# Output of a batch-norm stage: scale on VectorE into z's own place, shift on ScalarE, eight places instead of four

## The diff under test

For each output, VectorE first forms `s_all * a1 + z` in z's own place, and ScalarE then adds `c1` there; before, ScalarE formed `s_all * a1 + c1` in another buffer and VectorE then added z. In the third phase VectorE scales image i+1 at the end of its turn i. The four places of z and the four of the outputs become eight places, each for both; the first two hold their z already from the second phase. A place is loaded again when its output has been stored. In the tail the first image is done in two halves of 512 columns, and `c1` is computed after the first scaling. The statistics chain has a few steps fewer.

```diff
+        z_slot = (zb[:, 1, 0], zb[:, 0, 0], zin[:, 0], zin[:, 1], zin[:, 2], zin[:, 3], zb[:, 0, 1], zb[:, 1, 1])
...
+            def refill(i):
+                r = i % SLOTS
+                eng.wait_ge(out_stored[r], 16 * (i // SLOTS + 1))
+                if i + SLOTS < B:
+                    load_z(B - 1 - (i + SLOTS), r, 0)
+                elif i + SLOTS - B < RINGED:
+                    load_z(ring_images[i + SLOTS - B], r, 1)
...
 # ScalarE
+                def shift_out(i, z):
+                    wait_alone(eng, scaled_ready, first + i + 1)
+                    eng.activation(z, z, ACT.Identity, bias=c1[:, half:half + 1]).then_inc(out_ready, 1)
 
                 def turn_out(i, b, r, n):
-                    wait_alone(eng, out_stored[r], 16 * (first // 4 + n))
-                    eng.activation(tout[:, r], s_all[:, b], ACT.Identity, bias=c1[:, half:half + 1],
-                                   scale=a1[:, half:half + 1]).then_inc(tout_ready, 1)
-                    if half == 0:
-                        copy_first(1, i, plane_banks(4 * (r % 2)))
-                        copy_second(1, i, plane_banks(4 * (r % 2)))
-                        if in_batch(i - 1):
-                            square(1, i - 1, b + 1)
...
+                    if half == 1:
+                        shift_out(i, tail_z(b)[:, r])
+                        return
+                    shift_out(i, z_slot[r])
+                    copy_first(1, i, plane_banks(4 * (r % 2)))
+                    copy_second(1, i, plane_banks(4 * (r % 2)))
+                    if in_batch(i - 1):
+                        square(1, i - 1, b + 1)
...
 # VectorE
-                half_rstd(f)
-                chain(eng.tensor_tensor(a1[:, one], f(3), alpha_g[:, one], ALU.mult))
-                chain(eng.tensor_tensor(f(7), aggr[:, one, 0], a1[:, one], ALU.mult))
-                chain(eng.tensor_tensor(f(8), ch1[:, 1, one], f(7), ALU.subtract))
-                eng.tensor_tensor(c1[:, one], f(8), c0[:, one], ALU.add).then_inc(norm1_ready, 1)
+                chain(eng.tensor_scalar(f(2), f(1), f(1), f(0), ALU.mult, ALU.add))
+                chain(eng.reciprocal(f(3), f(2)))
+                chain(eng.scalar_tensor_tensor(a1[:, one], f(1), alpha_g[:, one], f(3), op0=ALU.mult, op1=ALU.mult))
...
+                def scale_out(b, z, cols):
+                    eng.scalar_tensor_tensor(z[:, cols], s_all[:, b, cols], a1[:, one], z[:, cols], op0=ALU.mult,
+                                             op1=ALU.add).then_inc(scaled_ready, 1)
...
                 def turn_out(i, b, r, n):
-                    if half == 0 and in_batch(i + 2):
-                        wait_alone(eng, conv_done[1], PLANES * (i + 1))
-                        inner_planes(b - 2, (r + 1) % 2)
                     if half == 0:
+                        if in_batch(i + 2):
+                            wait_alone(eng, conv_done[1], PLANES * (i + 1))
+                            inner_planes(b - 2, (r + 1) % 2)
                         add_outer(1, i, b, 4 * (r % 2))
-                    if half == 0 and in_batch(i + 2):
-                        outer_planes(b - 2, (r + 1) % 2)
-                    if half == 0:
+                        if in_batch(i + 2):
+                            outer_planes(b - 2, (r + 1) % 2)
+                        wait_alone(eng, scaled_ready, i + 1)
                         add_second(1, i, b)
-                    wait_alone(eng, tout_ready, first + i + 1)
...
-                    eng.tensor_tensor(tout[:, r], tout[:, r], z, ALU.add).then_inc(out_ready, 1)
+                        if in_batch(i + 1):
+                            scale_first_half(i + 1, b - 1, (r + 1) % SLOTS, n + (r + 1) // SLOTS)
+                        return
```

More of the change, by code:

```diff
@@ L66 @@
 LATE_Y, LATE_X = 3, 17
+SLOTS = 8
 RINGED = B - LATE_Y - LATE_X
@@ L189, in build @@
         w_t = p32[:, 0, 0:C]
+        shift1 = fold[:, 1, :, 4]
         second = p32[:, 1, 0:IC]
@@ L231, in build @@
         zin = xb.ap().rearrange("p a k n -> p (a k) n")
-        tout = zb.ap().rearrange("p a k n -> p (a k) n")
+        z_slot = (zb[:, 1, 0], zb[:, 0, 0], zin[:, 0], zin[:, 1], zin[:, 2], zin[:, 3], zb[:, 0, 1], zb[:, 1, 1])
         psum = ctx.enter_context(nc.psum_tensor("psum", [P, 8, HALF], fp32))
@@ L272, in build @@
         s_ready = [sem(f"s_ready{o}") for o in range(KT)]
-        z_loaded = [sem(f"z_loaded{i}") for i in range(4)]
+        z_loaded = [sem(f"z_loaded{i}") for i in range(SLOTS)]
         late_loaded, late_x_loaded = sem("late_loaded"), [sem(f"late_x_loaded{i}") for i in range(LATE_X)]
-        tout_ready, out_ready = sem("tout_ready"), sem("out_ready")
-        out_stored = [sem(f"out_stored{i}") for i in range(4)]
+        scaled_ready, out_ready = sem("scaled_ready"), sem("out_ready")
+        out_stored, resident_stored = [sem(f"out_stored{i}") for i in range(SLOTS)], sem("resident_stored")
         for e in (nc.sync, nc.scalar, nc.gpsimd, nc.tensor, nc.vector):
@@ L313, in build, with slot_loads, tail_z @@
         resident = list(range(LATE_Y)) + list(range(B - RINGED - 1, LATE_Y - 1, -1))
-        tail = [b for two in zip(ring_images, resident) for b in two] + resident[RINGED:]
+        pieces = [(resident[0], slice(0, HALF)), (resident[0], slice(HALF, N))]
+        pieces += [(b, slice(0, N)) for b in ring_images[0:4] + [
+            b for two in zip(resident[1:], ring_images[4:]) for b in two] + resident[1 + RINGED - 4:]]
         def output_turns(eng, half, emit):
             if half == 0:
-                pairs(eng, 0, B - 1, lambda i, r, n: emit(i, B - 1 - i, r, n), peel_front=4, peel_back=4, unroll=4)
-            else:
-                for i, b in enumerate(tail):
-                    emit(i, b, i % 4, i // 4)
+                pairs(eng, 0, B - 1, lambda i, r, n: emit(i, B - 1 - i, r, n), peel_front=SLOTS, peel_back=SLOTS,
+                      unroll=SLOTS)
+            else:
+                for i, (b, cols) in enumerate(pieces):
+                    emit(i, b, cols, None)
+        def slot_loads(r, n):
+            return 16 * n if r < 2 else 16 * (n + 1)
+        def tail_z(b):
+            if b in ring_images:
+                return z_slot[ring_images.index(b) % SLOTS]
+            return late_y[:, b] if b < LATE_Y else late_x[:, b - LATE_Y]
         @block.sync
@@ L404, in load_z @@
             def load_z(b, r, half):
-                eng.dma_start(zin[:, r], z_dram[b, half]).then_inc(z_loaded[r], 16)
+                eng.dma_start(z_slot[r], z_dram[b, half]).then_inc(z_loaded[r], 16)
+            def refill(i):
[5 more added lines that the diff above has]
+                    load_z(ring_images[i + SLOTS - B], r, 1)
             first_unread = [slot * 2 * N // WORDS for slot in range(LATE_X)]
@@ L418, in _ @@
                     eng.wait_ge(z_ready, 4 * B)
-                    for r in range(4):
+                    for r in range(2, 6):
                         load_z(B - 1 - r, r, 0)
@@ L422, in _ @@
                     eng.wait_ge(words_ready, B)
+                    for r in (6, 7):
+                        load_z(B - 1 - r, r, 0)
                     for i in range(LATE_Y):
@@ L427, in _ @@
                             load_late_x(slot)
[L429 to L432, removed]
-                    if half == 0:
-                        load_z(b - 4 if i + 4 < B else ring_images[r], r, int(i + 4 >= B))
+                if half == 0:
+                    for i, b in enumerate(range(B - 1, -1, -1)):
+                        eng.wait_ge(out_ready, i + 1)
+                        eng.dma_start(out_v[b, 0], z_slot[i % SLOTS]).then_inc(out_stored[i % SLOTS], 16)
+                        if i >= 2:
+                            refill(i - 2)
                         if b - 2 in first_unread:
                             load_late_x(first_unread.index(b - 2))
[L437 to L442, removed]
+                    refill(B - 2)
+                    refill(B - 1)
+                else:
+                    for i, (b, cols) in enumerate(pieces):
+                        eng.wait_ge(out_ready, B + i + 1)
+                        if b in ring_images:
+                            k = ring_images.index(b)
+                            eng.dma_start(out_v[b, 1], tail_z(b)).then_inc(out_stored[k % SLOTS], 16)
+                        else:
+                            eng.dma_start(out_v[b, 1, :, cols], tail_z(b)[:, cols]).then_inc(resident_stored, 16)
+                        if i >= 4 and pieces[i - 2][0] in ring_images[0:RINGED - SLOTS]:
+                            refill(B + ring_images.index(pieces[i - 2][0]))
+            for r in range(SLOTS):
+                eng.wait_ge(out_stored[r], 16 * (B // SLOTS + len(range(r, RINGED, SLOTS))))
+            eng.wait_ge(resident_stored, 16 * (B - RINGED + 1))
         @block.gpsimd
@@ L613, in _ @@
                 eng.wait_ge(norm1_ready, half + 1)
-                for i in range(2):
-                    eng.wait_ge(z_stored[i], 16 * (B // 2))
```

(52 more changed lines are left out.)

## What the kernel has to compute

```python
# layer 0: attention over the 1024 pixels of an image, then batch norm and x added
g, theta, phi = conv1x1(x, Wg, bg), conv1x1(x, Wth, bth), conv1x1(x, Wph, bph)
y = softmax(theta^T phi) @ g
wy = conv1x1(y, Ww, bw)
z = gamma0 * (wy - mean(wy)) * rsqrt(var(wy) + eps) + beta0 + x
# layer 1: 3x3 convolution of signs with binarized weights, batch norm and z added
s = conv3x3(sign(z), alpha * sign(weights))
out = gamma1 * (s - mean(s)) * rsqrt(var(s) + eps) + beta1 + z
```

## Baseline

| | before |
|---|---|
| time, median of 3 runs | 1502.41 us (1499.96 to 1504.44) |
| profiled execution, time / span | 1499.28 us / 1497.5 us |
| busy: TensorE, VectorE, ScalarE, GpSimd | 92%, 88%, 79%, 29% |
| mean DMA rate over the span | 239 GB/s |
| TensorE's last matmul of the third phase ends | about 1433.4 us |
| from there to the end of the span (tail) | about 64 us |

### Its profile

The page is one execution under the profiler, slowest core; times in us unless marked ns, Lnnn a source line. Parts: engine busy times, 40 slices in busy tenths (PEclk is TensorE's granted clock), DMA queues, the critical chain, the costliest instruction groups (busy, mean ns, idle before and its releaser), DMA issues.

```text
span 1497.5 us, 30697 instructions
## 1 busy us (share of the span) xinstructions
PE 1383.0 (92%) x9148; PEld 823.6 (55%) x9148; DVE 1324.6 (88%) x2202; ACT 1187.4 (79%) x1740; POOL 439.2 (29%) x395
## 2 busy tenths in 40 slices
PE   5999999999999999999999999969999999999920
PEld 2666666666666666666666665544444444444410
DVE  5888899889988998899889999868888888999976
ACT  5888888888888888888888877736777776888866
POOL 4444345434543454345434544210000000000000
PEclk9999999999999999999999999989999999999965
DMA  6988888888888888898888899968999997677789
GB/s 202 192 205 204 210 217 210 205 212 213 210 203 210 217 210 205 209 217 208 204 206 222 208 229 213 228 156 302 332 331 319 333 332 295 220 255 260 260 314 387
DMA packets 656453, 358.08 MB, mean 239 GB/s; under 512 B 605600, under 2 KB 606496, under 8 KB 656160
## 3 DMA queue, kind: packets, MB, share of 16 engines
q1 hardware_dynamic: 656416, 357.63, 87.3%
HBM read 122.69 MB, written 83.89 MB: 138 GB/s over the span
## 4 chain that ended last, share of the span: by engine, by line
PE 84%; DVE 7%; DMA 3%; issue 3%; ACT 2%; POOL 0%; SPq 0%; DVEq 0%; ACTq 0%
PE psum L1097 22%; PE psum L1011 20%; PE psum L937 14%; PE psum L939 13%; PE psum L938 13%; DMA out<-zb 2%; PE psum L983 2%; DVE p L710 1%; DVE p L706 1%; DMA pT<-p 1%; ACT zb L620 1%; DVE zb L928 1%; ACT p L521 0%; ACT raw L598 0%; DVE zb L855 0%
## 5 line engine op out<-in xcount | busy, mean ns | idle before, releaser
L706 DVE TENSOR_SCALAR_CACHE_REDUCE p<-psum 128x1024 f32<-128x1024 f32 x256 | 312.5, 1221 | 78.2 <-PE psum L1011 78.0
L1011 PE MATMUL psum<-tp 128*128 128x512 f16 x1536 | 373.3, 379 | 4.1 <-POOL tp L460 4.1
L710 DVE SCALAR_TENSOR_TENSOR p<-p,rden 128x1024 bf16<-128x1024 f32 x256 | 362.6, 1416 | 4.3 <-ACT p L521 3.8
L545 ACT ACTIVATE p<-psum,shift 128x1024 f32<-128x1024 f32 x256 | 285.0, 1113 | 87.3 <-DVE p L706 86.7
L521 ACT ACTIVATE p<-p,rden 128x1024 f16<-128x1024 f32 x256 | 293.9, 1148 | 71.1 <-DVE rden L689 69.8
L937 PE MATMUL psum<-pT,g 128*128 128x256 f16 x1024 | 279.0, 272 | 22.6 <-issue 21.0
L939 PE MATMUL psum<-pT,g 128*128 128x256 f16 x1024 | 279.0, 273 | 0.0
L938 PE MATMUL psum<-pT,g 128*128 128x256 bf16 x1024 | 279.0, 272 | 0.0
L1011 PEld LDWEIGHTS psum<-tp 128*128 128x128 f16 x1536 | 147.5, 98 | 162.7 <-POOL tp L460 4.3
L474 POOL TENSOR_TENSOR y<-y 128x256 f16<-128x256 f32 x128 | 97.5, 762 | 449.4 <-DVE y L720 449.4
L468 POOL TENSOR_TENSOR x<-x 128x512 bf16<-128x512 f32 x126 | 194.3, 1542 | 23.5 <-ACT x L541 23.5
(11 more groups left out here) (133 smaller groups left out, 2271.6 us busy)
## 6 DMA issues: line engine op xcount, KB each, us to landing
xb<-x SPq DMA_DIRECT2D x32, 1024.0 KB, 8.2
z_scratch<-zb SPq DMA_DIRECT2D x32, 1024.0 KB, 10.1
out<-zb SPq DMA_DIRECT2D x64, 512.0 KB, 3.0
x<-x SPq DMA_DIRECT2D x31, 1024.0 KB, 5.9
xb<-z_scratch SPq DMA_DIRECT2D x44, 512.0 KB, 4.8
y_scratch<-y SPq DMA_DIRECT2D x32, 512.0 KB, 2.9
yb<-y_scratch SPq DMA_DIRECT2D x32, 512.0 KB, 5.3
words<-z_scratch SPq DMA_DIRECT2D x17, 512.0 KB, 5.5
```

What stands on the lines that cost most here:

```text
L545: eng.activation(p32[:, t % 2], S[t % 2].rearrange("p a n -> p (a n)"), ACT.Exp, bias=shift[:, t % 2:t % 2 + 1], scale=SCORE_F, accum_out= ...
L706: eng.tensor_scalar(p32[:, t % 2], S[t % 2].rearrange("p a n -> p (a n)"), -SCORE_F, None, ALU.mult, ALU.min, accum_out=shift[:, t % 2:t % ...
L710: eng.scalar_tensor_tensor(p16_lo[:, nt % RING], p32[:, nt % 2], rden[:, nt % 2:nt % 2 + 1], p16[:, nt % RING, 0], op0=ALU.mult, op1=ALU.s ...
L1011: last = eng.matmul(S[t % 2][:, h], tp16[:, par, 0, stat, rows], tp16[:, par, 1, mov, h * HALF:(h + 1) * HALF], start=(stat == 0 and mov = ...
```

## Measured

The edit cost 2.1% of the run time.

| | before | after |
|---|---|---|
| time, median | 1501.18 us (4 runs, 1498.1 to 1504.44) | 1533.12 us (4 runs, 1529.87 to 1536.69) |
| ratio | | 1.021 (95%: 1.0189 to 1.023) |
| span of the profiled execution | 1497.5 us | 1528.1 us |
| last `s_all` of half 0 written to last `s_all` of half 1 written (third phase) | 1269.85 to 1435.49: 165.6 us | 1270.48 to 1473.39: 202.9 us |
| from there to the end (tail) | 62.0 us | 54.7 us |

The change makes the kernel slower by 32 us, 2.1%. The two spans differ by 30.6 us: +0.6 up to the third phase, +37.3 in it, -7.3 in the tail.

What follows compares the result with a forecast made beforehand. TensorE was taken to pace the third phase, VectorE nearly full, until the change closed a ring between ScalarE and VectorE. 1502 us, +33 for longer turns, -8 for the tail gave 1527 us, range 1514 to 1539.

Steps and rivals of the forecast that it cites:

- What paces the third phase: While the first half of outputs forms, TensorE sets the pace, 5.15 us per image; VectorE is busy 69.5 of 70 us.
- The ring from rows of before: Third phase: ScalarE's output start to copy end, 1.80 us, plus VectorE's addition to end of turn, 4.16 us; together 5.96 us.
- The handovers: Third phase: two handovers between ScalarE and VectorE per turn, estimated at 0.1 to 0.4 us together.
- The mis-sized term: Third phase: turns of about 6.2 us instead of 5.15, over about 31 turns, add 33 us.
- the turn before: Third phase of the old kernel: one turn taken as TensorE's 24 matmuls for one image, 5.15 us.
- The turn after: Third phase of the changed kernel: one turn takes about 6.2 us.
- The tail: After the third phase: fewer reloads among the stores and a partly filled hole before them save about 8 us together.
- The four reloads fewer: Tail, DMA engines full: four of eight 0.52 MB reloads move ahead, saving 4 x 1.28 = 5.1 us.
- The hole ahead of the first store: Before the tail's stores, DMA share 0.38 over 4 us: shorter chain and half-image first pieces save 2 to 3 us.
- The strongest way to the other side: Third phase: ScalarE's wait hides in unseen slack, TensorE stays the bound, only the tail's gain remains, 1494 us; faster: chance 0.10.
- The possible fall of TensorE's clock: Third phase: TensorE's idle fifth of a turn could lower its granted clock, putting the time above the range; no separate chance.
- the sum without the ring: Whole kernel: the old time of 1502 us with only the tail's gain of about 8 us, 1494 us.

## Review

### Why the prediction was right, and where its terms were off

**The main cause.** The kernel became slower because the new order closes a ring between two engines. VectorE scales output i at the end of its turn i-1; ScalarE's shift of i waits for that; ScalarE's first copy of image i stands behind the shift; VectorE's addition in turn i waits for the copy, and the next scaling stands at the end of that turn. Nothing in the ring can overlap with the rest of the ring, so a turn takes the sum, 6.0 us outside the loop and 6.5 us inside, where TensorE needs 5.18 us. With the shift moved behind the copies and all else kept, the kernel took 1494.12 us against 1533.12; with the matching wait alone put into the old kernel it took 1548.31 us against 1502.02.

**Direction and size.** Forecast was 1527 us, 1514 to 1539; measured 1533.12.

**What paces the third phase.** The prediction read TensorE as the pace, with VectorE nearly full, so that a wait between VectorE's steps can't be hidden. That was right: 326 matmuls in 70 us at full granted clock became 271, with the clock still at full. VectorE was even fuller than forecast for a while: from 1285 to 1330 us of the kernel before it was busy for all 45 us.

**The ring from rows of before.** 1.80 us on ScalarE and 4.16 us on VectorE were forecast, 5.96 together; measured 1.72 and 4.22, 5.94 together. The Trainium skill's page "PSUM — Partial Sum Buffer", section "Engine vs sequencer instructions", says that the queues of ScalarE, VectorE and GpSimd are strictly first in, first out. By that rule a waiting shift holds up the copy behind it, and the trace agrees: in one turn of the kernel after, the shift, held up for 2.33 us, started at 1382.52 us and the copy behind it only at 1383.57, though TensorE had finished that image's sums before 1378.11, when it began the next image.

**The handovers.** They were put at 0.1 to 0.4 us, 0.25 in the sum. Measured: 0.06 outside the loop and 0.59 inside, about 0.3 on average. That the one estimate came near the average was luck: neither kind of turn has it, and the prediction didn't tell the two apart. With the 16 turns of the loop written out, the kernel took 1523.03 us, and these turns took 6.0 us too. The Trainium skill's page "Advanced Engine Details and Errata", section "Control Flow Timing", gives about 51 ns for a branch and about 108 ns for a compare and branch. The loop's own branch comes once in eight turns, while all 16 turns are 0.5 us longer, so it is not the branch; what it is was only narrowed down to what stands in each turn.

**The mis-sized term.** The third phase was forecast at +33 us and measured at +37.3. Most of the gap comes from the turn before: it was taken as TensorE's 5.15 us, but from one `s_all` to the next it is 5.05 us on average. VectorE starts the phase behind TensorE and catches up: at 5.0 us a turn until about 1333 us, inside the loop as well as outside, and in the last turn but one, which has no planes to prepare and takes 3.23 us. Over 31 turns that is 3 us. The turn after, forecast at 6.2, measured 6.24: 1 us more. The first `s_all` of the phase comes another 0.6 us later.

**The tail.** Forecast -8 us, measured -7.3. The four reloads fewer were forecast at 5.1 us and measured as 2.1 MB less at 382 GB/s, 5.5 us. The hole ahead of the first store was to give 2 to 3 us and gave 1.8. Of these, 0.96 us lie ahead of the point where the constants for the first output are ready. VectorE starts the chain 1.02 us earlier, because it forms the last output of half 0 one turn earlier, but then stands 0.90 us waiting for ScalarE's last squares, so that gives almost nothing. What gives is the end of the chain: from the step that reads the squares to `c1` it took 2.67 us, and now to `a1`, which is enough for the first scaling, 1.86 us. The other 0.86 us lie between the constants and the first store (2.56 us before, 1.70 after), where the first image is done in two halves. How the tail's gain divides was read from the traces; no kernel took its parts singly.

**The strongest way to the other side** was that ScalarE's wait falls into slack and only the tail's gain is left, 1494 us. It did not happen, but the kernel with the shift moved back took 1494.12 us, so the sum without the ring, 1502 - 8, was right. The possible fall of TensorE's clock did not come: it waits 1.10 us for the copy in a turn of 6.5 us, and the granted clock reads 1.00, which is the 2.4 GHz level.

### What to carry to other kernels

Before handing an operation's halves to two engines, draw the circle: from the second engine's step, through everything that its queue executes behind it, to what the first engine waits for next. If it closes within one turn, the turn is at least the sum around it, whatever the engines' shares say. Where an output step has slack and an intermediate that another engine needs has none, put the output step behind it in the queue; here that one line was worth 39 us. And inside a ring, price handovers by rows from the same kind of turn: 0.03 us for each written out, up to 0.47 us in the loop.

### What the runs showed of the hardware that was not expected

- The same handover from ScalarE's copy to VectorE's addition takes 0.03 us in a written-out turn and 0.47 us in a turn of the loop, where three waits against a register's value, each with a counting step, stand ahead of the addition. Without the ring (the kernel with the shift moved), the loop's turns take 5.07 to 5.26 us, those outside 5.07 to 5.27 but for the last turns, and this cost doesn't show.
- Adding only a bias to 1024 fp32 elements took ScalarE 1.15 us, where scale and bias both from columns, on int16, had taken 1.24; the input type changed too, so no run shows which of the two it is. On VectorE, scale and add of int16 and fp32 took 1.28 us, where the plain fp32 addition had taken 1.22.
